# Both gated sums of the expert rows at the end of VectorE's step, and the gates' exponential behind two chunks of z

## The chip, the cores and the metric

The kernel runs on one core of one Trainium2 chip. The metric is the time of one execution on the device in microseconds; the time before is the median of three runs, 2060.5 us (2056.21 to 2061.59). Engines: TensorE (PE in the profile, PEld its weight loads), VectorE (DVE), ScalarE (ACT), GpSimd (POOL) and SyncE (SP, which issues the plain DMAs).

## What is computed

The reference is two blocks of a network over 8192 tokens (128 sequences of 64) of 128 numbers each:

```
x = x + tanh(g_xattn[0]) * L0_xattn(layernorm(x), ctx, ctx, ...)   # 16 heads, projections
x = x + tanh(g_ffn[0])   * L0_ffn(layernorm(x), ...)               # 8 experts, top 2, capacity 1280
x = x + tanh(g_xattn[1]) * L1_xattn(layernorm(x), ctx, ctx)        # 16 heads, band of 4, no projections
x = x + tanh(g_ffn[1])   * L1_ffn(layernorm(x), ...)               # 16 gated experts' q, k, v, o
```

In `L0_ffn` each token's two experts are run over gathered rows. What this document turns on is its last part: for each token, the two expert rows times their gates are added to the token's hidden state, and the sum is normalized:

```
out = zeros.at[tok].add(y * gate)
out = layer_norm(out + hidden_states, gamma, beta)
```

In `L1_ffn` each token has weights `rw` over 16 experts: a softmax over the gated logits that are above zero (its exponential is the gates' exponential of the title). The inputs of q, k and v are the token times `rw`, then causal attention over 128 tokens follows, and the output of each expert's o projection is weighted with `rw` and summed (z).

## The kernel before

The tokens lie in 64 tiles (T) of 128, one token a partition. The program has five parts, one after the other: a loop over the tiles for `L0_xattn` and the router, the routing (a search for thresholds on VectorE), the experts' matmuls over gathered rows (their results go to `expert_rows` in HBM), and then one loop over the tiles for all that is left: the experts' gated sums and their normalization, `L1_xattn` and `L1_ffn`. The change lies in this last loop.

Nothing plans that loop but the order in which it is written. Each engine has its own function `step(k, off)`, and `run_steps` calls it for the steps `off` = -4 to T + 4 (68): some steps written out at each end, those in the middle as a loop of two steps a turn. A step is a software pipeline: for the tile `off + lag` it does what belongs to that lag, and `has(lag)` says whether there is such a tile. `n` is the number of the step, `m = n - 3` (`E_LAG`) the tile whose L1_ffn is under way. The engines meet through counting semaphores alone: `after(engine, semaphore, count)` waits, `.then_inc` raises. An engine takes its instructions in the order written. `dve.drain()` lets VectorE finish what it has before the next instruction reads it.

VectorE's step (line 1098), in order:
- the first gated sum for tile `off + 4` (line 1109): `moe` = fetched row of slot 0 times its gate, plus `hres`; it waits for the fetched rows
- `maxima` (line 776) and `shift_scores` (line 781) of L1_xattn's scores, read from PSUM; `weigh` (line 1088), the xs product of 16 x 128 numbers a partition, from SBUF to SBUF
- the second gated sum (line 1121), into `moe2`, which raises `merged`
- statistics of two tiles (lines 1124, 1126), the attention's scores `sc` and their maximum (lines 1131, 1133)
- `norm_heads`: `rc` (line 817), which waits for TensorE's value products (`av`, line 1446), and `osb`; then the residual, the gates' logits, `rwz` (line 1157), `nomax` (line 1163), which raises `g_in`, the one-hot masks, `gpr` (line 1186), which waits for the gates' exponential (`g_ex`), and the normalizations (lines 1192 to 1199), which wait for GpSimd's `root`
- `keep_low_shares` (line 1094), four times: the low fp16 shares of xs, read from the PSUM banks that TensorE filled (`xsT`)
- the low half of `aoT` (line 1219), which waits for ScalarE's high half

TensorE's step (line 1609) begins, once VectorE has read the last of the four PSUM banks (`xsT_lo`), with the band product (line 1626) and the scores (line 1430), which `maxima` waits for; then, behind `ao_lo`, the transposes of the probabilities (line 1438), projections (line 1604, four times twelve), the value products (line 1446), the z products (line 1678), and the transposes of xs (line 1594), which need ScalarE to have read z from the same banks.

ScalarE's step (line 1342) has, behind the exponential of the attention (line 1385), `weight_outputs` in four chunks of four experts (line 1339: z from PSUM to SBUF, times `rwz`), with the gates' exponential (line 1390) behind the first chunk, and then the high shares of xs (line 1328) and the high half of `aoT` (line 1407).

GpSimd's step adds z's 16 experts up (lines 712, 715, 718, 724), takes the inverse roots (line 682), scales and adds the normalized sums to x (lines 688 to 692), and fetches the expert rows for tile `off + 6` with two indirect DMAs (line 675), once `merged` says that their buffer is free (two buffers).

Of the kernel before, what the change touches and what calls it, by code (L numbers as in the profile page):

```python
# [19 lines left out]
ALU = mybir.AluOpType  # L20
# [11 lines left out]
T = N // P  # L32
# [16 lines left out]
E_LAG = 3  # L49
# [14 lines left out]
def build(nc, x, ctx_in, g_xattn, g_ffn, Wq, bq, Wk, bk, Wv, bv, Wo, bo, Wr, br, W1, b1, W2, b2,  # L64
          gamma, beta, token_mask, sim_matrix, gates, q_proj, k_proj, v_proj, o_proj, out):
    with ExitStack() as stack:
# [64 lines left out]
        hres = sb("hres", [P, T, DM])  # L131
# [65 lines left out]
        gate = sb("gate", [P, T, 2])  # L197
# [214 lines left out]
        def tile(a, k, off):  # L412

            if k is None:
                return a[:, off]
            half = a[:, :, :].rearrange("p (k j) d -> p k j d", j=2)
            return half[:, bass.ds(k + off // 2, 1), off % 2, :].rearrange("p o d -> p (o d)")
# [10 lines left out]
        def run_steps(engine, first, last, before, behind, step, between=None, at=0):  # L428

            lo = -before  # L430
            hi = T - 1 - behind
            hi -= (hi - lo + 1) % 2
            turns = [0, (hi - lo + 1) // 2]
            if between:
                turns.insert(1, (at - lo) // 2)
            for s in range(first, lo):
                step(None, s)
            for start, end in zip(turns[:-1], turns[1:]):
                if start:
                    between()  # L440
                with engine.Fori(start, end) as k:
                    for j in range(2):
                        step(k, lo + j)
            for s in range(hi + 1, last + 1):
                step(None, s)
# [294 lines left out]
        def _(dve):  # L740
# [342 lines left out]
            def weigh(k, off):  # L1083

                i = number(k, off)
                after(dve, xsT_p, i * 4)
                after(dve, h_kept, T + i + 1)
                dve.tensor_tensor(xs[:, :, :], tile(hres, k, off).unsqueeze(1).broadcast_to([P, E1, DM]),  # L1088
                                  tile(rw, k, off).unsqueeze(2).broadcast_to([P, E1, DM]), ALU.mult).then_inc(xs_s, 1)

            def keep_low_shares(i, buffer, c):

                after(dve, xsT_s, i * 4 + c + 1)
                dve.scalar_tensor_tensor(xsT[:, buffer, 1, 4 * c:4 * c + 4, :].rearrange("p e t -> p (e t)"), psS[:, c, :], SHARE,  # L1094
                                         xsT[:, buffer, 0, 4 * c:4 * c + 4, :].rearrange("p e t -> p (e t)"),
                                         ALU.mult, ALU.subtract).then_inc(xsT_lo, 1)

            def step(k, off):
                n = number(k, off)

                def has(lag):
                    return k is not None or 0 <= off + lag < T

                m = n - E_LAG
                if has(4):

                    gt = tile(gate, k, off + 4)
                    dve.wait_ge(fetched_s[off % 2], (n + 4 - off % 2) * 16 + 32)
                    dve.scalar_tensor_tensor(moe[:, :], fetched[:, off % 2, 0, :], gt[:, 0:1], tile(hres, k, off + 4), ALU.mult, ALU.add)  # L1109
                if has(1):  # L1110
                    maxima(T + n + 1)
                dve.drain()  # L1112
                if has(1):
                    shift_scores(T + n + 1, (off + 1) % 2)
                if has(1 - E_LAG):
                    weigh(k, off - E_LAG + 1)
                if has(3):

                    after(dve, x2_s, 2 * n + 8)
                if has(4):  # L1120
                    dve.scalar_tensor_tensor(moe2[:, :], fetched[:, off % 2, 1, :], gt[:, 1:2], moe[:, :], ALU.mult, ALU.add).then_inc(merged, 1)  # L1121
                dve.drain()  # L1122
                if has(3):
                    dve.bn_stats(stats[:, 1, :], tile(xres, k, off + 3))
# [47 lines left out]
                if has(-1):  # L1172
                    dve.tensor_copy(ixf[:, :], ix8[:, 0:2])
                dve.drain()
                if k is not None or off <= T + 1:
                    dve.tensor_scalar(veps[:, 0:3], mv[:, :, 1], EPS, None, ALU.add).then_inc(variances, 1)  # L1176
                if has(-1):

# [5 lines left out]
                    dve.drain()  # L1184
                    after(dve, g_ex, n)
                    dve.tensor_tensor_reduce(gpr[:, :], gex[:, :], oneh[:, :], 1.0, 0.0, ALU.mult, ALU.add, gsum[:, :])
                if k is not None or off <= T + 1:
                    after(dve, roots, n + 5)
                if has(4):

# [22 lines left out]
                if has(1 - E_LAG):  # L1213
                    for c in range(2, 4):
                        keep_low_shares(m + 1, (off + 1 - E_LAG) % 2, c)
                if has(-1 - E_LAG):

                    after(dve, ao_s, m)
                    dve.scalar_tensor_tensor(aoT[:, 1, :], psT[:, 0:P], ao_scale[:, 0:1], aoT[:, 0, :],  # L1219
                                             ALU.mult, ALU.subtract).then_inc(ao_lo, 1)  # L1220
                dve.drain()

            run_steps(dve, -4, T + 4, -5, 4, step)

        @block.scalar
        def _(act):
# [115 lines left out]
            def step(k, off):  # L1342
# [3 lines left out]
                def has(lag):  # L1346
                    return k is not None or 0 <= off + lag < T
# [36 lines left out]
                    after(act, rwz_s, m - 1)  # L1384
                    act.activation(pr[:, :], sc[:, :], ACT.Exp, bias=scmax[:, 0:1], accum_out=scsum[:, :]).then_inc(pr_e, 1)
                if has(-2 - E_LAG):
                    weight_outputs(k, off - 2 - E_LAG, 0)
                if has(-1):
                    after(act, g_in, n)
                    act.activation(gex[:, :], relu[:, :], ACT.Exp, bias=nomax[:, 0:1]).then_inc(g_ex, 1)  # L1390
                if has(-2 - E_LAG):
                    for c in range(1, 4):
                        weight_outputs(k, off - 2 - E_LAG, c)
                if has(1 - E_LAG):
                    for c in range(2):
# [335 lines left out]
```

## Time and profile before

| | |
|---|---|
| median of three runs | 2060.5 us |
| the profiled execution, its own time | 2059.4 us |
| its span, first to last instruction | 2057.7 us |
| TensorE busy (matmul) | 1719.8 us, 84% |
| VectorE busy | 1497.0 us, 73% |
| ScalarE busy | 1168.2 us, 57% |
| GpSimd busy | 1009.9 us, 49% |
| mean granted TensorE clock | 0.926 |
| chain that ended last, largest shares | PE 37%, DVE 20%, DVEq 18%, ACT 11% |

The last loop begins at about 790 us and ends the program. "Busy" counts an instruction from its start to its end, also where it is held up in between. The share of the last chain says what was found on the way back from the last instruction; "DVEq" is VectorE's sequencer, waiting or working on registers.

### The profile page before, as it was taken

To read this page: it belongs to the slowest core of one execution; us is meant where nothing else is said; L and a number is where in the kernel's file an instruction comes from. 1 tells how busy PE (TensorE), PEld (TensorE's weight loads), DVE (VectorE), ACT (ScalarE), POOL (GpSimd) and SP (SyncE) were. 2 spreads that over 40 slices of the span, in tenths; PEclk is the share of its full clock that TensorE was granted. 3 is DMA by queue.
4 is the path that set the end of the run, shared out by engine and by line. 5 is a ranking of instruction groups with operands and counts; after the bars stand their busy time and mean duration, and the time that the engine had idled before them with its cause. 6 is when DMAs were issued, how large, how long until landed. Compare 5 with 4: busy or idle time off the path is not lost.

```text
span 2057.7 us, 53147 instructions
## 1 busy us (share of the span) xinstructions
PE 1719.8 (84%) x15277; PEld 1305.9 (63%) x15277; DVE 1497.0 (73%) x4591; ACT 1168.2 (57%) x3374; POOL 1009.9 (49%) x1504
## 2 busy tenths in 40 slices
PE   3977999960139884799999999999999999999996
PEld 2866888850028784666666666666666666666663
DVE  2777888867861113778888888888888888888762
ACT  2866888840003332346666666666666666666665
POOL 2322333320014444436666666666666666666455
PEclk9988999975559997699999999999999999999999
DMA  5000000000114562111011101110111011101000
GB/s 180 18 17 16 23 23 22 24 17 11 23 12 85 79 80 48 25 18 23 17 21 23 23 17 21 23 23 17 22 23 23 17 22 23 23 16 22 12 5 7
DMA packets 91187, 58.81 MB, mean 29 GB/s; under 512 B 16768, under 2 KB 82688, under 8 KB 91136
## 3 DMA queue, kind: packets, MB, share of 16 engines
q1 hardware_dynamic: 84480, 44.57, 7.5%
q0 software_dynamic: 6656, 13.64, 6.5%
q8 instruction: 22, 0.36, 0.1%
q14 instruction: 29, 0.24, 0.0%
HBM read 44.28 MB, written 13.89 MB: 28 GB/s over the span
## 4 chain that ended last, share of the span: by engine, by line
PE 37%; DVE 20%; DVEq 18%; ACT 11%; issue 9%; DMA 3%; POOL 1%; SPq 1%; ACTq 0%; POOLq 0%
PE psP L1604 8%; DVEq L1122 8%; ACT arena L1339 7%; PE psO L1446 7%; DVEq L1112 4%; PE psR L1438 4%; PE psS L1566 3%; DVE moe L1109 2%; PE psS L1430 2%; DVE moe L1121 2%; PE psS L1594 2%; ACT pT L1236 2%; PE psR L1576 2%; PE psO L1576 2%; DVE arena L936 2%
## 5 line engine op out<-in xcount | busy, mean ns | idle before, releaser
L1604 PE MATMUL psP<-w,xsT 128*128 128x384 f16 x3072 | 542.6, 327 | 2.3 <-ACT qkv L1353 2.3
L1604 PEld LDWEIGHTS psP<-w,xsT 128*128 128x128 f16 x3072 | 300.8, 98 | 186.1 <-issue 4.1
L1339 ACT ACTIVATE arena<-psS,rwz 128x128 f32<-128x128 f32 x1024 | 275.1, 387 | 11.9 <-PE psS L1678 8.1
L712 POOL TENSOR_TENSOR arena<-arena 128x512 f32<-128x512 f32 x192 | 247.8, 1291 | 36.2 <-POOL arena L712 20.8
L1446 PE MATMUL psO<-vx,pT 128*64 128x18 f32 x4096 | 240.8, 214 | 1.5 <-ACT pT L1236 1.4
L1236 ACT COPY pT<-psR 128x512 f32<-128x512 f32 x256 | 151.8, 593 | 151.6 <-PE psR L1438 151.6
L1446 PEld LDWEIGHTS psO<-vx,pT 128*64 128x64 f32 x4096 | 228.0, 141 | 5.3 <-issue 1.5
L659 POOL DMA_INDIRECT rows_in<-h_rows,token x80 | 75.7, 946 | 242.4 <-DVE token L1053 144.5
L682 POOL TENSOR_TENSOR root<-veps,powr 128x3 f32<-128x3 f32 x70 | 62.0, 885 | 260.8 <-DVE veps L1176 260.8
L1438 PE MATMUL psR<-ident,es 128*128 128x128 f32 x1024 | 170.9, 291 | 14.8 <-ACT pT L1236 13.6
L1678 PE MATMUL psS<-wo,aoT 128*128 128x512 f16 x768 | 178.5, 382 | 0.9 <-DVE aoT L1219 0.9
L776 DVE TENSOR_REDUCE mx<-psS 128x16 f32<-128x1024 f32 x128 | 156.0, 1219 | 21.4 <-PE psS L1430 14.9
L675 POOL DMA_INDIRECT fetched<-expert_rows,fetch_row x128 | 129.8, 1014 | 75.8 <-POOL fetch_row L671 53.4
L1094 DVE SCALAR_TENSOR_TENSOR xsT<-psS,xsT 128x512 f16<-128x512 f32 x256 | 159.0, 683 | 10.4 <-ACT xsT L1328 8.7
L781 DVE TENSOR_TENSOR es<-psS,mx 128x1024 f32<-128x1024 f32 x128 | 156.4, 1222 | 9.4 <-issue 8.6
L1594 PE MATMUL psS<-ident,arena 128*128 128x128 f32 x1024 | 145.5, 279 | 20.1 <-ACT arena L1339 20.0
L1088 DVE TENSOR_TENSOR arena<-hres,rw 128x2048 f32 (+1 forms) x64 | 155.0, 2422 | 0.6 <-issue 0.6
L1438 PEld LDWEIGHTS psR<-ident,es 128*128 128x128 f32 x1024 | 117.1, 145 | 51.4 <-ACT pT L1236 25.4
L715 POOL TENSOR_TENSOR arena<-arena 128x256 f32<-128x256 f32 x64 | 143.6, 2244 | 11.4 <-POOL arena L712 11.4
L1328 ACT ACTIVATE xsT<-psS 128x512 f16<-128x512 f32 x256 | 146.8, 695 | 0.1
L1594 PEld LDWEIGHTS psS<-ident,arena 128*128 128x128 f32 x1024 | 115.8, 142 | 43.6 <-ACT arena L1339 37.5
L1249 ACT ACTIVATE es<-es 128x1024 f32<-128x1024 f32 x128 | 135.7, 1060 | 6.2 <-DVE es L781 4.1
(300 smaller groups left out, 3387.4 us busy)
## 6 DMA issues: line engine op xcount, KB each, us to landing
ctok<-in_ctx_dram SPq DMA_DIRECT2D x128, 64.0 KB, 1.8
vdup<-in_ctx_dram SPq DMA_DIRECT2D x128, 64.0 KB, 3.2
expert_rows<-rows_out SPq DMA_DIRECT2D x40, 128.0 KB, 1.9
h_rows<-hres SPq DMA_DIRECT2D x32, 128.0 KB, 1.8
arena<-in_L_ffn_W_dram SPq DMA_DIRECT2D x16, 256.0 KB, 4.2
out_dram<-result SPq DMA_DIRECT2D x64, 64.0 KB, 2.4
fetched<-expert_rows,fetch_row POOLq DMA_INDIRECT x128, 3.5
rows_in<-h_rows,token POOLq DMA_INDIRECT x80, 4.2
```

Of the source, the lines that this page charges most:

```text
L712: pool.tensor_tensor(z[:, 0:4, :], z[:, 0:4, :], z[:, 4 * c:4 * c + 4, :], ALU.add).then_inc(z_half, 1)
L776: dve.tensor_reduce(mx[:, :].rearrange("p (g a) -> p g a", g=G), s4, AX.X, ALU.max)
L781: dve.tensor_tensor(es[:, buffer].rearrange("p g b (a k) -> p g (b a) k", k=SEQ), s4, mx[:, :].rearrange("p (g a) -> p g a", g=G).unsqueez ...
L1094: dve.scalar_tensor_tensor(xsT[:, buffer, 1, 4 * c:4 * c + 4, :].rearrange("p e t -> p (e t)"), psS[:, c, :], SHARE, xsT[:, buffer, 0, 4 * ...
L1122: dve.drain()
L1236: act.copy(pT[:, b].rearrange("p g k -> p (g k)"), psR[:, :]).then_inc(pT_sb, 1)
L1339: w = act.activation(z[:, e, :], psS[:, c, (e % 4) * DM:(e % 4 + 1) * DM], ACT.Copy, scale=rwz[:, off % 2, e:e + 1])
L1438: m = pe.transpose(psR[:, g * P:(g + 1) * P], es[:, buffer, g, b, :], ident[:, :])
L1446: m = pe.matmul(o_ps[b * SEQ:(b + 1) * SEQ, head:head + 3:2, :], pT[:, b, g, h * SEQ:(h + 1) * SEQ], vx[:, buffer, b, g, h, :, :], start=T ...
L1594: w = pe.transpose(psS[:, c, (e % 4) * P:(e % 4 + 1) * P], xs[:, e, :], ident[:, :])
L1604: w = pe.matmul(psP[:, 0:3 * DM], xsT[:, buffer, x_part, e, :], w16[:, w_part, e, :], start=(e == 0 and part == 0), stop=(e == E1 - 1 and ...
L1678: w = pe.matmul(psS[:, c, :], aoT[:, a_part, :], wo16[:, w_part, 4 * c:4 * c + 4, :], start=(part == 0), stop=(part == 2))
```

## The change

It edits the last loop alone. On VectorE both gated sums go to the end of the step, for tile `off + 5` instead of `off + 4`: the first in front of the low half of `aoT`, with a drain of its own behind it, the second behind it. The wait on `x2_s` goes ahead of the xs product, and the loop has one more step, -5, in which only these sums are done. On ScalarE the gates' exponential goes behind the second chunk of z instead of the first.

```diff
                 m = n - E_LAG
-                if has(4):
-
-                    gt = tile(gate, k, off + 4)
-                    dve.wait_ge(fetched_s[off % 2], (n + 4 - off % 2) * 16 + 32)
-                    dve.scalar_tensor_tensor(moe[:, :], fetched[:, off % 2, 0, :], gt[:, 0:1], tile(hres, k, off + 4), ALU.mult, ALU.add)
                 if has(1):
                     maxima(T + n + 1)
                 dve.drain()
                 if has(1):
                     shift_scores(T + n + 1, (off + 1) % 2)
+                if has(3):
+
+                    after(dve, x2_s, 2 * n + 8)
                 if has(1 - E_LAG):
                     weigh(k, off - E_LAG + 1)
-                if has(3):
-
-                    after(dve, x2_s, 2 * n + 8)
-                if has(4):
-                    dve.scalar_tensor_tensor(moe2[:, :], fetched[:, off % 2, 1, :], gt[:, 1:2], moe[:, :], ALU.mult, ALU.add).then_inc(merged, 1)
                 dve.drain()
...
-                if k is not None or off <= T + 1:
+                if k is not None or -4 <= off <= T + 1:
...
                 if has(1 - E_LAG):
                     for c in range(2, 4):
                         keep_low_shares(m + 1, (off + 1 - E_LAG) % 2, c)
+                if has(5):
+
+                    j = (off + 1) % 2
+                    gt = tile(gate, k, off + 5)
+                    dve.wait_ge(fetched_s[j], (n + 5 - j) * 16 + 32)
+                    dve.scalar_tensor_tensor(moe[:, :], fetched[:, j, 0, :], gt[:, 0:1], tile(hres, k, off + 5), ALU.mult, ALU.add)
+                    dve.drain()
                 if has(-1 - E_LAG):
 
                     after(dve, ao_s, m)
                     dve.scalar_tensor_tensor(aoT[:, 1, :], psT[:, 0:P], ao_scale[:, 0:1], aoT[:, 0, :],
                                              ALU.mult, ALU.subtract).then_inc(ao_lo, 1)
-                dve.drain()
-
-            run_steps(dve, -4, T + 4, -5, 4, step)
+                if has(5):
+                    dve.scalar_tensor_tensor(moe2[:, :], fetched[:, j, 1, :], gt[:, 1:2], moe[:, :], ALU.mult, ALU.add).then_inc(merged, 1)
+                dve.drain()
+
+            run_steps(dve, -5, T + 4, -5, 5, step)
...
                 if has(-2 - E_LAG):
-                    weight_outputs(k, off - 2 - E_LAG, 0)
+                    for c in range(2):
+                        weight_outputs(k, off - 2 - E_LAG, c)
                 if has(-1):
                     after(act, g_in, n)
                     act.activation(gex[:, :], relu[:, :], ACT.Exp, bias=nomax[:, 0:1]).then_inc(g_ex, 1)
                 if has(-2 - E_LAG):
-                    for c in range(1, 4):
+                    for c in range(2, 4):
                         weight_outputs(k, off - 2 - E_LAG, c)
```

VectorE, from the last low share of a step over the loop's turn into the next step, in the kernel before:

```order
L1094 SCALAR_TENSOR_TENSOR xsT<-psS,xsT 128x512
L1219 SCALAR_TENSOR_TENSOR aoT<-psT,ao_scale,aoT 128x128
L441 REGISTER_ALU
L441 COMPARE_AND_BRANCH
L1109 SCALAR_TENSOR_TENSOR moe<-fetched,gate,hres 128x128
L776 TENSOR_REDUCE mx<-psS 128x16
L781 TENSOR_TENSOR es<-psS,mx 128x1024
L1088 TENSOR_TENSOR arena<-hres,rw 128x2048
L1121 SCALAR_TENSOR_TENSOR moe<-fetched,gate,moe 128x128
L1124 BN_STATS stats<-xres 128x6
```

The first sum stands between the loop's turn and the maxima, the second between the xs product (`arena<-hres,rw`) and the statistics.

The same place in the changed kernel, whose lines are numbered a little differently:

```order
L1094 SCALAR_TENSOR_TENSOR xsT<-psS,xsT 128x512
L1214 ISA
L1214 SCALAR_TENSOR_TENSOR moe<-fetched,gate,hres 128x128
L1219 SCALAR_TENSOR_TENSOR aoT<-psT,ao_scale,aoT 128x128
L1222 ISA
L1222 SCALAR_TENSOR_TENSOR moe<-fetched,gate,moe 128x128
L441 REGISTER_ALU
L441 COMPARE_AND_BRANCH
L776 TENSOR_REDUCE mx<-psS 128x16
L781 TENSOR_TENSOR es<-psS,mx 128x1024
L1088 TENSOR_TENSOR arena<-hres,rw 128x2048
```

Both sums and their register instructions (`ISA`) now stand ahead of the loop's turn, around the low half of `aoT`, and the maxima come first behind it.

ScalarE, from the attention's exponential to the high shares of xs, in a step that is written out, before:

```order
L1385 ACTIVATE pr,scsum<-sc,scmax 128x128
L1339 ACTIVATE arena<-psS,rwz 128x128 x4
L1390 ACTIVATE gex<-relu,nomax 128x16
L1339 ACTIVATE arena<-psS,rwz 128x128 x12
L1328 ACTIVATE xsT<-psS 128x512 x2
```

and in the changed kernel:

```order
L1387 ACTIVATE pr,scsum<-sc,scmax 128x128
L1341 ACTIVATE arena<-psS,rwz 128x128 x8
L1393 ACTIVATE gex<-relu,nomax 128x16
L1341 ACTIVATE arena<-psS,rwz 128x128 x8
L1330 ACTIVATE xsT<-psS 128x512 x2
```

The gates' exponential (`gex`) now stands behind eight of the sixteen instructions on z instead of four.

## Rows read from the trace of the kernel before

**Rows 1.** Busy time by stretch: stretch, its length, each engine, clock, DMA share, GB/s

```profile
904.90:1897.30 992.40, 950.17 (x7847) 662.73 (x7846) 851.61 (x2386) 642.80 (x1959) 656.45 (x795) 1.00 0.10 21
```

**Rows 2.** VectorE's timeline, `rc` in five steps: start us, us, what, idle before

```profile
904.90 0.26 DVE L817 RECIPROCAL rc<-psO 128x16 f32<-128x16 f32 x1 [1.41 <-PE psO L1446]
...
1504.18 0.26 DVE L817 RECIPROCAL rc<-psO 128x16 f32<-128x16 f32 x1
...
1897.28 0.25 DVE L817 RECIPROCAL rc<-psO 128x16 f32<-128x16 f32 x1
...
1915.51 0.26 DVE L817 RECIPROCAL rc<-psO 128x16 f32<-128x16 f32 x1 [0.80 <-PE psO L1446]
...
1933.53 0.26 DVE L817 RECIPROCAL rc<-psO 128x16 f32<-128x16 f32 x1 [1.24 <-PE psO L1446]
```

**Rows 3.** Waits from 904.9 to 1897.3 us: us in total, times, longest us

```profile
DVE rc L817 <- PE psO L1446: 1.6, 2, 1.4
...
PE psS L1626 <- DVE xsT L1094: 22.5, 53, 0.5
...
ACT gex L1390 <- DVE nomax L1163: 48.7, 53, 1.0
```

**Rows 4.** Groups by form, 1088 to 1987 us: count, busy us, mean ns, idle before

```profile
L1109 DVE SCALAR_TENSOR_TENSOR moe<-fetched,gate,hres 128x128 f32<-128x128 f32 x44 | 67.9, 1542 | 27.5 <-issue 27.5
```

**Rows 5.** Timeline of the fill, 794 to 800 us: a fetch and a sum

```profile
795.76 0.94 POOL L675 DMA_INDIRECT fetched<-expert_rows,fetch_row  x1 [0.30 <-issue]
796.20 0.35 DVE L1109 SCALAR_TENSOR_TENSOR moe<-fetched,gate,hres 128x128 f32<-128x128 f32 x1 [8.01 <-DMA fetched<-expert_rows,fetch_row]
```

**Rows 6.** Timeline of VectorE around the end of a step, 1502 to 1534 us

```profile
1502.16 0.81 DVE L1121 SCALAR_TENSOR_TENSOR moe<-fetched,gate,moe 128x128 f32<-128x128 f32 x1
...
1508.40 0.17 DVE L1186 CUSTOM_DVE_ANT_0 gpr<-gex,oneh 128x16 f32<-128x16 f32 x1
...
1510.74 2.48 DVE L1094 SCALAR_TENSOR_TENSOR xsT<-psS,xsT 128x512 f16<-128x512 f32 x4
1513.62 0.35 DVE L1219 SCALAR_TENSOR_TENSOR aoT<-psT,ao_scale,aoT 128x128 f16<-128x128 f32 x1 [0.40 <-ACT aoT L1407]
1514.39 1.77 DVE L1109 SCALAR_TENSOR_TENSOR moe<-fetched,gate,hres 128x128 f32<-128x128 f32 x1 [0.43 <-issue]
1516.09 1.21 DVE L776 TENSOR_REDUCE mx<-psS 128x16 f32<-128x1024 f32 x1
1517.45 1.23 DVE L781 TENSOR_TENSOR es<-psS,mx 128x1024 f32<-128x1024 f32 x1 [0.16 <-issue]
1518.60 2.44 DVE L1088 TENSOR_TENSOR arena<-hres,rw 128x2048 f32 x1
...
1533.44 1.35 DVE L1109 SCALAR_TENSOR_TENSOR moe<-fetched,gate,hres 128x128 f32<-128x128 f32 x1 [0.85 <-issue]
```

**Rows 7.** Timeline of GpSimd at the same places: second fetch, first and third addition

```profile
1513.76 0.94 POOL L675 DMA_INDIRECT fetched<-expert_rows,fetch_row  x1 [0.30 <-issue]
1514.72 1.28 POOL L712 TENSOR_TENSOR arena<-arena 128x512 f32<-128x512 f32 x1
...
1517.61 1.27 POOL L712 TENSOR_TENSOR arena<-arena 128x512 f32<-128x512 f32 x1 [0.17 <-POOL arena L712]
...
1533.35 1.29 POOL L712 TENSOR_TENSOR arena<-arena 128x512 f32<-128x512 f32 x1
```

**Rows 8.** Timeline of TensorE: value products, band product, first transposes, value products after the loop

```profile
1501.83 1.83 PE L1446 MATMUL psO<-vx,pT 128*64 128x18 f32 x32
...
1513.46 0.60 PE L1626 MATMUL psS<-band,ident_bf 128*128 128x256 bf16 x4 [0.37 <-DVE xsT L1094]
...
1514.65 0.66 PE L1438 MATMUL psR<-ident,es 128*128 128x128 f32 x4
...
1913.63 1.83 PE L1446 MATMUL psO<-vx,pT 128*64 128x18 f32 x32
```

**Rows 9.** Timeline of ScalarE: three chunks of z behind the gates' exponential

```profile
1507.04 3.18 ACT L1339 ACTIVATE arena<-psS,rwz 128x128 f32<-128x128 f32 x12
```

More of the change, by code:

```diff
@@ L1186, in step @@
                     dve.tensor_tensor_reduce(gpr[:, :], gex[:, :], oneh[:, :], 1.0, 0.0, ALU.mult, ALU.add, gsum[:, :])
-                if k is not None or off <= T + 1:
+                if k is not None or -4 <= off <= T + 1:
                     after(dve, roots, n + 5)
```

## The prediction

> **What bounds the kernel now.** I read the table by stretch first, then the waits, then one step in order of time. The table of the stretch from 904.9 to 1897.3 us [rows 1] holds the 53 steady steps of the last layers' loop, half of the span: TensorE is busy for 950.2 of 992.4 us at full granted clock, VectorE for 851.6. Both are near the bound, so the question is which waits for the other. The starts of the first instruction of a step that reads the value products (`rc`, line 817) lie 992.38 us apart over 53 steps [rows 2], 18.72 us a step.
>
> The waits of that stretch [rows 3] show who waits. VectorE waits for TensorE's value products in 2 steps of 53; in the others it comes to `rc` late. TensorE waits 22.5 us for VectorE's low shares (line 1094) ahead of its band product. ScalarE waits 48.7 us (0.92 us a step) for the gates' input.
>
> Where VectorE loses its time is in the two gated sums: the first takes 1.54 us on average [rows 4] and the second 0.81 [rows 6], while the same instruction takes 0.35 us in the fill [rows 5]. The step's end shows why [rows 6, 7]: the first sum starts at 1514.39 and ends at 1516.16; GpSimd's addition of z starts at 1514.72 and ends at 1516.00. In the next step the sum starts at 1533.44, GpSimd's addition at 1533.35, and they end at 1534.79 and 1534.64. Each time the sum ends some 0.15 us behind GpSimd: it waits for it. The indirect fetch does not do that: in the fill a sum runs at 0.35 us wholly inside a fetch instruction [rows 5]. The Trainium skill, "SBUF — State Buffer", Who interferes with whom, says that a VectorE instruction with two SBUF inputs and a GpSimd instruction that reads SBUF exclude one another for the whole instruction, whichever starts first; the 1.77 and 1.35 us agree.
>
> **The step as two loops.** I call K the end of the low shares: 1510.74 + 2.48 = 1513.22 [rows 6]. Two chains close on `rc`.
>
> Chain 1, VectorE's own: K, then `aoT` low (ends 1513.97), first sum, maxima, shift, xs product (line 1088), second sum, statistics, `rc`. It sets the step now: `rc` is at 1504.18 [rows 2], one step after it K + 9.68.
>
> Chain 2, through TensorE: K, band product at 1513.46 [rows 8], scores, transposes, projections, value products, `rc`. The value products end at 1501.83 + 1.83 = 1503.66, so 0.52 us before `rc`. One step on they end at 1522.38, that is 8.92 us behind the band product's start. Where VectorE waits for them, `rc` starts 0.05 us after them or so (1913.63 + 1.83 = 1915.46, `rc` at 1915.51 [rows 2, 8]).
>
> **The change, part by part.**
> 1. First sum, from behind `aoT` low and the loop's turn to in front of `aoT` low, one tile ahead. There VectorE stood idle for 0.40 us between K and 1513.62 [rows 6], waiting for ScalarE. The sum, started at K, meets GpSimd's fetches (until 1514.70 [rows 7]) and not its additions, so I take 0.35 us. An added drain lies behind it, 0.15 to 0.2 us by the gap behind the drain ahead of the shift (1516.09 + 1.21 = 1517.30 to 1517.45 [rows 6]). `aoT` low then starts at about K + 0.5 against K + 0.40, ends at K + 0.85. TensorE needs it for its first transposes at 1514.65 = K + 1.43 [rows 8]: 0.5 us to spare, cost 0.
> 2. Second sum, from between xs product and statistics to behind `aoT` low: 0.35 us, K + 0.85 to K + 1.2, before GpSimd's addition at K + 1.50. Its semaphore lets GpSimd overwrite a fetched buffer; that comes earlier than before, cost 0. The sums now read one step less behind the fetch, whose instruction ends at 1514.70 [rows 7]: 17 us are left for it to land, and today's 18 to 36 show no wait in the steady steps. Cost 0.
> 3. Maxima then start at the later of the scores' end and K + 1.2 plus the drain (0.2) or, where the loop turns, up to the 0.85 us idle of today [rows 6]: K + 1.5 to K + 2.0. Now they start at 1516.09 = K + 2.87. With the second sum's 0.73 us gone as well, VectorE is ready for `rc` some 1.6 to 2.1 us sooner: 0.9 + 0.73 = 1.6, and 1.37 + 0.73 = 2.1.
> 4. The xs product reads two SBUF inputs itself, and starts 2.51 us after the maxima (1518.60 less 1516.09), so at K + 4.0 to K + 4.5. GpSimd's third addition runs from 1517.61 = K + 4.39 to K + 5.66 [rows 7]. At worst the product waits for its end and ends at K + 5.66 + 2.44 = K + 8.1; `rc` needs 1.21 us more (today from the second sum's end at 1502.97 to 1504.18), K + 9.31. Chain 2 asks for 0.24 + 8.92 + 0.05 = K + 9.21. Cost 0 to 0.1 us; I take 0.
> 5. The gates' exponential behind two chunks of z. ScalarE now does one chunk, waits 0.92 us for the gates' input, then does three chunks in 3.18 us [rows 9]. After it, the second chunk (a third of 3.18, 1.06 us) fills that wait, and the last chunk ends 0.8 to 0.9 us sooner. VectorE reads the exponential at 1508.40 [rows 6]; today it is there before 1507.04 + 0.1, where the next chunk starts, and the second chunk could hold it back to about 1507.4. So it is hidden, and its gain shortens ScalarE's and TensorE's part before `aoT`, whose high half ends 0.4 us after K today. K itself comes from VectorE alone (`rc` to K is 9.04 us with no wait for another engine over 0.3 us), so alone it gives little. Value: 0.
> 6. One more step in front (-5) does the first tile's sums where step -4 did; the fill's `rc` already waits for TensorE (1.41 us [rows 2]). Cost 0 to 1 us, taken as 0.
>
> **The sum.** Chain 1 falls by 1.6 to 2.1 us and stops binding; chain 2 sets the step. From K: 0.24 us to the band product, 8.92 to the value products' end, 0.05 to `rc`, 9.04 back to K: 18.25 us. The measured 18.72 less 18.25 is 0.47 us, times 53 steps 25 us. The step after the loop (18.23 us) gives 0.2, nothing else moves. The profiled execution took 2059.4 us, 1.1 below the median of the runs; 2059.4 - 25 = 2034 us, set against a median of 2060.5.
>
> **Bounds.** The nearest rows for a VectorE without these sums are after the loop: `rc` at 1915.51 and 1933.53 [rows 2], 18.02 us apart, and both waited for TensorE. That code is written out, without the register instructions that stand ahead of `rwz` and `rw` in the loop, which is why I don't take it. 0.70 us times 53 is 37 us: lower end 2022. The other bound is no gain, or a loss: below. [...]
>
> **Rivals.**
> - *Deeper gain* (0.10): with VectorE waiting at `rc`, the loop's register instructions around it are hidden too and the step nears 18.02: 2020 to 2026 us. For it: the step after the loop. Against it: those at `rwz` stand behind the wait.
> - *Part of it* (0.12): the xs product loses the port in each step and pushes `rc` over chain 2, or GpSimd's additions, pushed back by it, end at K + 9.4 and make ScalarE's first chunk late. 0.1 to 0.35 us of 0.47 are left: 2041 to 2054 us.
> - *Locked out, no gain* (0.10): the second sum doesn't get the port before GpSimd's addition, or the fetch blocks as the addition does. Then it ends at K + 2.8, maxima start at K + 3.1 to K + 3.5, and `rc`, 6.16 us later (4.95 to the xs product's end, 1.21 on), is ready at K + 9.3 to K + 9.7, or some tenths later where the xs product meets another addition; today it is K + 9.68: 2055 to 2065 us. For it: at 1514.39 the sum started 0.33 us before GpSimd's addition and still waited for all of it. Against it: it would start 0.6 us before it.
> - *Slower* (0.08): the first sum itself is held as long as today, 1.77 us. Then `aoT` low ends at K + 1.77 + 0.1 + 0.35 = K + 2.2, and TensorE, which took its transposes up at K + 1.43, stands for 0.8 us a step. 18.25 + 0.8 = 19.05, 0.33 over today, times 53 is 17 us: 2077 us. It decides from a first sum of 1.45 us on (K + 1.43 and the gain's 0.47, less the 0.45 of drain and `aoT` low). It needs GpSimd's additions to start 1.5 us earlier against VectorE than now, and their order behind the fetches speaks against that.
> - The change might not do what it says; the order of instructions shows both sums moved, so I give it nothing.
>
> **The numbers.** My case has 0.60, 2027 to 2041 us. Range for 8 in 10: from the deeper case to the middle of the partial one and a little over, 2021 to 2052. A difference under 0.3% (6 us) can't be told from none: faster 0.60 + 0.10 + 0.12 = 0.82, same 0.10, slower 0.08.
>
> **What would show it.** Right: both sums at 0.35 us at K, beside the fetches; `rc` waiting for TensorE's value products in nearly all steps, 18.25 us apart; TensorE's wait ahead of the band product left or grown, since K still comes from VectorE; ScalarE's wait for the gates' input gone. Wrong: a sum over 1 us; TensorE's first transposes waiting for `aoT` low; a step under 18.0 us, which would say that `rc` to K is not fixed.

## The result, and the profile after

The changed kernel takes 2029.76 us (median of four, 2026.03 to 2032.94) against 2058.36 us before in the same comparison: the ratio is 0.986, 95% interval 0.9832 to 0.9888, a gain of 28.6 us where 25 were forecast. The profiled execution took 2026.96 us, its span is 2024.9.

The table of the steady stretch, the 53 steps from 900.9 to 1864.9 us (columns as in [rows 1]):

```profile
900.90:1864.90 964.00, 928.49 (x7845) 664.36 (x7844) 765.00 (x2385) 640.71 (x1961) 657.03 (x794) 1.00 0.11 22
```

The same steps took 992.38 us before. VectorE is busy for 86.6 us less though it does the same work: an instruction counts as busy while it is held up, and the two sums are held no more. TensorE is busy for 928.5 of 964 us.

The waits between 904.9 and 1870 us, to be set beside [rows 3]:

```profile
DVE rc L817 <- PE psO L1449: 71.7, 53, 1.4
...
PE psS L1629 <- DVE xsT L1094: 35.1, 53, 1.2
```

VectorE now waits for the value products in each of the 53 steps, 1.35 us a time, where it did in 2. ScalarE's 48.7 us for the gates' input are gone from the list. TensorE's wait ahead of the band product grew from 22.5 to 35.1 us.

The sums' groups by form, 1088 to 1860 us, beside [rows 4]:

```profile
L1222 DVE SCALAR_TENSOR_TENSOR moe<-fetched,gate,moe 128x128 f32<-128x128 f32 x43 | 16.3, 379 | 0.0
...
L1214 DVE SCALAR_TENSOR_TENSOR moe<-fetched,gate,hres 128x128 f32<-128x128 f32 x43 | 14.4, 334 | 0.0
```

0.33 and 0.38 us on average against 1.54 and 0.81. The second sum had been held too, at the end of a chain of two holds. These are rows of the kernel before:

```profile
1499.80 2.44 DVE L1088 TENSOR_TENSOR arena<-hres,rw 128x2048 f32 x1
1500.27 2.56 POOL L715 TENSOR_TENSOR arena<-arena 128x256 f32<-128x256 f32 x1 [0.18 <-POOL arena L712]
```

The xs product ran until 1502.24, and GpSimd's fourth addition, which takes 0.73 us elsewhere, until 1502.83. The second sum, started at 1502.16, ended at 1502.97, 0.14 us behind that addition.

One step of the changed kernel in order of time, all engines, with most rows left out:

```profile
1501.16 0.26 DVE L817 RECIPROCAL rc<-psO 128x16 f32<-128x16 f32 x1 [1.33 <-PE psO L1449]
...
1501.82 2.17 ACT L1341 ACTIVATE arena<-psS,rwz 128x128 f32<-128x128 f32 x8 [1.46 <-PE psS L1681]
...
1503.84 0.35 ACT L1393 ACTIVATE gex<-relu,nomax 128x16 f32<-128x16 f32 x1
...
1504.04 2.22 ACT L1341 ACTIVATE arena<-psS,rwz 128x128 f32<-128x128 f32 x8
...
1506.15 1.09 ACT L1330 ACTIVATE xsT<-psS 128x512 f16<-128x512 f32 x2
...
1507.28 0.34 DVE L1202 TENSOR_SCALAR rw<-gpr,grec 128x16 f32 x1 [0.19 <-issue]
...
1507.53 2.47 DVE L1094 SCALAR_TENSOR_TENSOR xsT<-psS,xsT 128x512 f16<-128x512 f32 x4
...
1509.92 0.33 DVE L1214 SCALAR_TENSOR_TENSOR moe<-fetched,gate,hres 128x128 f32<-128x128 f32 x1
...
1510.33 0.61 PE L1629 MATMUL psS<-band,ident_bf 128*128 128x256 bf16 x4 [0.62 <-DVE xsT L1094]
1510.34 0.35 DVE L1219 SCALAR_TENSOR_TENSOR aoT<-psT,ao_scale,aoT 128x128 f16<-128x128 f32 x1
1510.61 0.39 DVE L1222 SCALAR_TENSOR_TENSOR moe<-fetched,gate,moe 128x128 f32<-128x128 f32 x1
1510.67 0.94 POOL L675 DMA_INDIRECT fetched<-expert_rows,fetch_row  x1 [0.30 <-issue]
...
1511.52 0.66 PE L1441 MATMUL psR<-ident,es 128*128 128x128 f32 x4
1511.64 1.27 POOL L712 TENSOR_TENSOR arena<-arena 128x512 f32<-128x512 f32 x1
1511.66 1.22 DVE L776 TENSOR_REDUCE mx<-psS 128x16 f32<-128x1024 f32 x1 [0.66 <-PE psS L1433]
...
1514.19 2.33 DVE L1088 TENSOR_TENSOR arena<-hres,rw 128x2048 f32 x1
...
1514.54 3.11 POOL L712 TENSOR_TENSOR arena<-arena 128x512 f32<-128x512 f32 x1 [0.17 <-POOL arena L712]
...
1517.34 1.83 PE L1449 MATMUL psO<-vx,pT 128*64 128x18 f32 x32
...
1519.39 0.26 DVE L817 RECIPROCAL rc<-psO 128x16 f32<-128x16 f32 x1 [1.41 <-PE psO L1449]
```

K, the end of the low shares, is now 1507.53 + 2.47 = 1510.00. Read from there: the first sum runs at once, `aoT` low ends at K + 0.69, long before TensorE's transposes at K + 1.52. The second sum starts at K + 0.61 and is through at K + 1.00, 0.64 us before GpSimd's addition. The maxima wait for the scores and start at K + 1.66 (K + 2.87 before). The xs product comes first this time, and GpSimd's third addition is the one that is held: 3.11 us instead of 1.27. Then VectorE waits 1.41 us for the value products. The steps are 18.23 and 18.11 us long in turn, 18.19 on average over the 53.

### The profile page after: what moved, and what is told of

Same layout as the page of the kernel before. It is cut to its first block, busy times and chain, and to the rows that moved or that the text cites. A ratio compares the mean times of both kernels' runs of the same rounds, so it can differ in the third digit from the quotient of the medians.

```text
span 2024.9 us, 53194 instructions
## 1 busy us (share of the span) xinstructions
PE 1695.2 (84%) x15277; PEld 1306.1 (65%) x15277; DVE 1411.5 (70%) x4591; ACT 1165.3 (58%) x3374; POOL 1006.8 (50%) x1504
## 4 chain that ended last, share of the span: by engine, by line
PE 55%; DVE 19%; issue 8%; DVEq 7%; ACT 4%; DMA 3%; POOL 2%; SPq 1%; POOLq 0%; ACTq 0%
PE psP L1607 14%; PE psO L1449 11%; PE psR L1441 7%; PE psS L1433 4%; DVE xsT L1094 3%; PE psS L1569 3%; DVEq L1215 2%; PE psS L1681 2%; ACT pT L1238 2%; PE psS L1629 2%; DVE arena L936 2%; PE psR L1579 2%; PE psO L1579 2%; DMA rows_in<-h_rows,token 2%; ACT arena L1341 1%
## 5 line engine op out<-in xcount | busy, mean ns | idle before, releaser
L712 POOL TENSOR_TENSOR arena<-arena 128x512 f32<-128x512 f32 x192 | 341.7, 1780 | 36.1 <-POOL arena L712 20.8
L659 POOL DMA_INDIRECT rows_in<-h_rows,token x80 | 75.7, 946 | 238.7 <-DVE token L1053 144.2
L1330 ACT ACTIVATE xsT<-psS 128x512 f16<-128x512 f32 x256 | 141.4, 619 | 0.1
L1597 PE MATMUL psS<-ident,arena 128*128 128x128 f32 x1024 | 131.0, 275 | 1.0 <-DVE arena L1088 0.6
L1681 PEld LDWEIGHTS psS<-wo,aoT 128*128 128x128 f16 x768 | 70.8, 99 | 80.2 <-issue 4.0
```

The lines of the kernel that those rows point to most:

```text
L712: pool.tensor_tensor(z[:, 0:4, :], z[:, 0:4, :], z[:, 4 * c:4 * c + 4, :], ALU.add).then_inc(z_half, 1)
L1597: w = pe.transpose(psS[:, c, (e % 4) * P:(e % 4 + 1) * P], xs[:, e, :], ident[:, :])
L1681: w = pe.matmul(psS[:, c, :], aoT[:, a_part, :], wo16[:, w_part, 4 * c:4 * c + 4, :], start=(part == 0), stop=(part == 2))
```

## The experiments

"Step" is the distance from `rc` to `rc`, averaged over the same 53 steps of the profiled execution: 18.72 us before, 18.19 in the changed kernel. All times are medians (of four or five executions, of two for e9 and e10), compared with the kernel before, which took 2056.65 us beside e1 to e4, 2058.04 beside e5 to e8 and 2059.9 beside e9 and e10.

**e1, the sums' move alone.** The changed kernel with ScalarE's part undone:

```diff
                 if has(-2 - E_LAG):
-                    for c in range(2):
-                        weight_outputs(k, off - 2 - E_LAG, c)
+                    weight_outputs(k, off - 2 - E_LAG, 0)
                 if has(-1):
                     after(act, g_in, n)
                     act.activation(gex[:, :], relu[:, :], ACT.Exp, bias=nomax[:, 0:1]).then_inc(g_ex, 1)
                 if has(-2 - E_LAG):
-                    for c in range(2, 4):
+                    for c in range(1, 4):
                         weight_outputs(k, off - 2 - E_LAG, c)
```

> The changed kernel with the gates' exponential back behind the first chunk of z: the sums' move alone. My theory: it holds nearly the whole gain. The step (from rc to rc) stays set by TensorE's value products, as in the changed kernel (18.17 us against 18.72 before); at most the 0.1 us that VectorE's low shares waited for ScalarE in the kernel before come back, so 18.17 to 18.30 us a step, 24 to 29 us under the kernel before. Rival: the exponential's place is half of the gain; then the step is 18.4 us or more and the gain 15 us or less.

2033.74 us, ratio 0.9893 (0.9875 to 0.9911), 22.9 us under the kernel before; step 18.33 us. So the sums alone take 0.40 of the 0.53 us, a little less than expected, and the exponential's place the last 0.14. Where those lie is seen on the timeline of e1:

```profile
1482.36 0.26 DVE L817 RECIPROCAL rc<-psO 128x16 f32<-128x16 f32 x1 [1.41 <-PE psO L1448]
...
1488.20 1.16 ACT L1330 ACTIVATE xsT<-psS 128x512 f16<-128x512 f32 x2
...
1488.55 0.33 DVE L1202 TENSOR_SCALAR rw<-gpr,grec 128x16 f32 x1 [0.19 <-issue]
1488.91 2.48 DVE L1094 SCALAR_TENSOR_TENSOR xsT<-psS,xsT 128x512 f16<-128x512 f32 x4
```

`rc` to K is 9.03 us, as in the kernel before; in the changed kernel it is 8.84. Of these 0.19 us, 0.11 lie right ahead of the low shares: they start 0.36 us behind the start of `rw` here and 0.25 there (1507.28 to 1507.53). ScalarE's first high share, by my estimate half of the row's 1.16 or 1.09 us, is done at about 1488.8 here, just ahead of the low shares, and at about 1506.7 there, long before them. So the low shares waited for it, though no row lists so short a wait. The other 0.08 us lie between `rc` and `rw`, and what they are is not shown.

**e2, the exponential's move alone**, on the kernel before (the diff of e1 the other way round).

> The kernel before with the gates' exponential behind two chunks of z and nothing else. My theory: no change within 3 us. aoT may come up to 0.4 us sooner, but the first sum behind it then only waits longer for the end of GpSimd's addition, which sets the maxima's start: step 18.72 to 18.65, the first sum's mean rises from 1.54 us. Rival: ScalarE's chain sets the step in the kernel before, and the step falls by 0.2 us or more (over 10 us).

2038.33 us, ratio 0.9913 (0.9897 to 0.993): 18.3 us faster. My theory said nothing would change; it fell. The steps are 18.73 and 18.02 us long in turn. Two neighbouring steps of e2 show why, VectorE and GpSimd:

```profile
1497.62 0.33 DVE L1219 SCALAR_TENSOR_TENSOR aoT<-psT,ao_scale,aoT 128x128 f16<-128x128 f32 x1
...
1498.38 0.35 DVE L1109 SCALAR_TENSOR_TENSOR moe<-fetched,gate,hres 128x128 f32<-128x128 f32 x1 [0.42 <-issue]
...
1499.34 1.27 POOL L712 TENSOR_TENSOR arena<-arena 128x512 f32<-128x512 f32 x1
...
1517.17 1.56 DVE L1109 SCALAR_TENSOR_TENSOR moe<-fetched,gate,hres 128x128 f32<-128x128 f32 x1 [0.85 <-issue]
1517.29 1.27 POOL L712 TENSOR_TENSOR arena<-arena 128x512 f32<-128x512 f32 x1
```

With `aoT` sooner, the first sum starts 0.96 us ahead of GpSimd's addition in the step without the loop's turn, and is free; in the step with the turn it starts 0.12 us ahead and is held to the addition's end, as before. Its mean falls to 0.97 us. So the port works as I said, but I took "held" as given, where 0.4 us on another engine decide it.

**e3, no sums at all.** The first sum and its drain are left out, and in place of the second stands `dve.tensor_copy(moe[:, 0:2], gt[:, 0:2]).then_inc(merged, 1)`; `moe2` is set to one once, ahead of the loop. The result then lacks the experts' part.

> The changed kernel without both gated sums (the experts' rows are fetched but not added; a two-element copy raises the semaphore in their place), so block 2 is left out of the result. My theory: the sums cost nothing any more where they now stand, since VectorE waits 1.37 us at rc in each step: step 18.1 to 18.2 us, the same as the changed kernel within 3 us, and VectorE's wait at rc grows to some 2 us. Rival: the two sums and their drain still push the low half of aoT or the maxima on TensorE's path: the step falls by 0.1 us or more, 5 us in all.

2027.78 us, ratio 0.9864 (0.9848 to 0.9881), step 18.18 us: the changed kernel's time. Where they now stand, the two sums cost nothing. But VectorE's wait at `rc` did not grow to 2 us, as I had expected. Its waits in e3 from 904.9 to 1870 us:

```profile
DVE rc L818 <- PE psO L1448: 71.7, 53, 1.4
DVE mx L777 <- PE psS L1432: 50.9, 53, 1.2
```

The wait at `rc` is the same 71.7 us. What VectorE saves it waits ahead of the maxima for the scores, 50.9 us against 33.0 in the changed kernel.

**e4, GpSimd's additions ahead of its fetches.** The changed kernel with

```diff
+                if k is not None or 0 <= off - SUM_LAG + 1 < T:
+                    combine(k, off - SUM_LAG + 1)
                 if k is not None or 0 <= off + 6 < T:
                     fetch(k, off + 6)
...
-                if k is not None or 0 <= off - SUM_LAG < T:
-                    combine(k, off - SUM_LAG)
                 if k is not None or off <= T + 1:
                     step(k, off)
+                elif 0 <= off - SUM_LAG + 1 < T:
+                    combine(k, off - SUM_LAG + 1)
...
-            run_steps(pool, -4, T - 1 + SUM_LAG, -SUM_LAG, 6, step_both)
+            run_steps(pool, -4, T - 2 + SUM_LAG, -SUM_LAG, 6, step_both)
```

> The changed kernel with GpSimd's additions of z ahead of its two fetches instead of behind them: same work, other neighbours for the sums. By the port theory GpSimd's additions (1.27 us each, back to back) now run when the first sum wants to start: it takes 1 us or more instead of 0.34, the low half of aoT comes at K + 1.5 to K + 1.9, the second sum is held too, and TensorE's first transposes (K + 1.4) wait for it: step 18.3 to 18.8 us, 5 to 30 us slower than the changed kernel. Rival: the sums were slow in the kernel before for their place on VectorE (behind the loop's turn and the register instructions), not for the port: then both stay at 0.34 to 0.39 us and the time does not change.

2047.58 us, ratio 0.9957 (0.9943 to 0.9972), step 18.53 us: two thirds of the gain are lost and VectorE's program is the same. The groups by form in e4 (1088 to 1860 us), and one row of TensorE's timeline:

```profile
L1216 DVE SCALAR_TENSOR_TENSOR moe<-fetched,gate,hres 128x128 f32<-128x128 f32 x42 | 52.1, 1241 | 0.0
L1224 DVE SCALAR_TENSOR_TENSOR moe<-fetched,gate,moe 128x128 f32<-128x128 f32 x42 | 45.5, 1083 | 0.0
```

```profile
1500.54 0.65 PE L1443 MATMUL psR<-ident,es 128*128 128x128 f32 x4 [0.24 <-DVE aoT L1221]
```

The sums are slow by their neighbour on GpSimd and not by their place on VectorE. The held first sum makes the low half of `aoT` late, and TensorE's first transposes wait for it.

**e5, both sums behind `aoT` low.** The changed kernel with the block of `aoT` low ahead of the first sum and its drain; nothing is added.

> The changed kernel with the low half of aoT ahead of both sums instead of between them. The first sum then starts at K + 0.8 instead of K, the second, a drain later, at K + 1.25 to K + 1.35, some 0.3 us ahead of GpSimd's first addition (K + 1.6). By the runs so far a sum that starts 0.33 us ahead of the addition is held for all of it, one that starts 0.96 us ahead is not. So the port theory expects the second sum at 1.3 to 1.7 us on average (the first stays at 0.35), the maxima at K + 3 and VectorE's wait at rc down from 1.37 us to near 0: step 18.2 to 18.5 us, 1 to 15 us slower than the changed kernel. Rival: only the first sum's place ahead of the loop's turn mattered; both stay at 0.35 us and the time does not change.

2068.57 us, ratio 1.0046 (1.003 to 1.0063): slower than the kernel before, and far outside what I expected; step 18.89 us. One step of e5:

```profile
1501.32 0.34 DVE L1219 SCALAR_TENSOR_TENSOR moe<-fetched,gate,hres 128x128 f32<-128x128 f32 x1
...
1501.85 2.09 DVE L1222 SCALAR_TENSOR_TENSOR moe<-fetched,gate,moe 128x128 f32<-128x128 f32 x1 [0.18 <-issue]
...
1502.51 1.27 POOL L712 TENSOR_TENSOR arena<-arena 128x512 f32<-128x512 f32 x1
...
1504.52 1.23 DVE L776 TENSOR_REDUCE mx<-psS 128x16 f32<-128x1024 f32 x1 [0.58 <-issue]
...
1508.13 0.35 ACT L1383 COPY qkT<-psT 128x256 f32<-128x256 f32 x1
...
1508.54 0.49 PE L1665 MATMUL psT<-qkT 128*128 128x128 f32 x2 [0.62 <-ACT qkT L1383]
```

The second sum starts 0.66 us ahead of the addition and is held for 2.09 us. The first is free. What I had not priced is what follows: the maxima start at 1504.52 instead of some 1502.8 (less the 1.74 us of the hold), so ScalarE's long exponential of the scores and its copy `qkT` behind it come late for TensorE. TensorE's wait for `qkT`, which the changed kernel does not have, is in the waits of e5 (1088 to 1860 us), for its weight loads and its matmuls:

```profile
PEld psT L1665 <- ACT qkT L1383: 33.3, 40, 1.2
...
PE psT L1665 <- ACT qkT L1383: 17.8, 40, 0.8
```

**e9 and e10, the edge.** The changed kernel with two (e9) or five (e10) copies of 16 numbers ahead of the second sum:

```diff
                 if has(5):
+                    for q in range(2):
+                        dve.tensor_copy(prn[:, 16 * q:16 * q + 16], iota16[:, :])
                     dve.scalar_tensor_tensor(moe2[:, :], fetched[:, j, 1, :], gt[:, 1:2], moe[:, :], ALU.mult, ALU.add).then_inc(merged, 1)
```

> The changed kernel with two copies of 16 numbers ahead of the second sum, which delay it by some 0.15 us (it then starts some 0.85 us ahead of GpSimd's first addition instead of 1.0). The runs so far put the edge between 0.66 us (held) and 0.85 us (free): the second sum stays under 0.45 us and the step at 18.2 us, within 3 us of the changed kernel. Rival (no edge but a chance that falls off slowly): a part of the second sums is held, its mean is 0.6 us or more.

> The changed kernel with five such copies ahead of the second sum, a delay of some 0.35 us (start some 0.65 us ahead of the addition). By the edge all second sums of the steady steps are held until the addition's end: mean about 2.0 us, maxima at K + 3, step 18.4 to 18.9 us, 10 to 35 us slower than the changed kernel, though only 0.4 us of work were added a step where VectorE waits 1.37 us. Rival: VectorE's wait at rc swallows the 0.35 us and nothing changes.

e9: 2033.81 us, ratio 0.9872 (0.9844 to 0.9901), step 18.19 us, nothing lost that can be told. e10: 2076.71 us, ratio 1.0081 (1.0051 to 1.011), step 18.95 us, slower by 43 us than e9 and by 17 than the kernel before, which is more than I had expected. First e9, then e10, VectorE and GpSimd:

```profile
1516.48 0.34 DVE L1224 SCALAR_TENSOR_TENSOR moe<-fetched,gate,moe 128x128 f32<-128x128 f32 x1
...
1517.34 1.28 POOL L712 TENSOR_TENSOR arena<-arena 128x512 f32<-128x512 f32 x1
```

```profile
1508.00 2.05 DVE L1224 SCALAR_TENSOR_TENSOR moe<-fetched,gate,moe 128x128 f32<-128x128 f32 x1
...
1508.61 1.29 POOL L712 TENSOR_TENSOR arena<-arena 128x512 f32<-128x512 f32 x1
```

0.86 us ahead of the addition the sum takes 0.34 us, 0.61 us ahead it takes 2.05. It is an edge: five small copies instead of two cost 43 us.

**e6 to e8, what sets the step now.** If the step is `rc` to K on VectorE and K to `rc` through TensorE, work taken out of the first half should come back in full. e6 moves the two aggregates that don't need `rc` (of `stats` 1 and 0) ahead of it, into VectorE's wait. e7 moves the low shares ahead of three instructions that nothing near needs, and on GpSimd the fetch ahead of the norm, which waits for the squares:

```diff
+                if k is not None or 0 <= off + 6 < T:
+                    fetch(k, off + 6)
                 if k is not None or 0 <= off < T:
...
-                if k is not None or 0 <= off + 6 < T:
-                    fetch(k, off + 6)
...
-                dve.drain()
-                if has(-1):
-                    dve.reciprocal(grec[:, :], gsum[:, :])
-                if has(0):
-
-                    dve.tensor_tensor_reduce(hsq[:, :], hn[:, :], hn[:, :], 1.0, 1e-12, ALU.mult, ALU.add, squares[:, 0:1]).then_inc(squares_s, 1)
-                dve.drain()
-                if has(-1):
-                    dve.tensor_scalar(tile(rw, k, off - 1), gpr[:, :], grec[:, 0:1], None, ALU.mult)
                 if has(1 - E_LAG):
                     for c in range(2):
...
                 if has(1 - E_LAG):
                     for c in range(2, 4):
                         keep_low_shares(m + 1, (off + 1 - E_LAG) % 2, c)
+                dve.drain()
+                if has(-1):
+                    dve.reciprocal(grec[:, :], gsum[:, :])
+                if has(0):
+
+                    dve.tensor_tensor_reduce(hsq[:, :], hn[:, :], hn[:, :], 1.0, 1e-12, ALU.mult, ALU.add, squares[:, 0:1]).then_inc(squares_s, 1)
...
-                    dve.drain()
+                dve.drain()
...
                     dve.scalar_tensor_tensor(aoT[:, 1, :], psT[:, 0:P], ao_scale[:, 0:1], aoT[:, 0, :],
                                              ALU.mult, ALU.subtract).then_inc(ao_lo, 1)
+                if has(-1):
+                    dve.tensor_scalar(tile(rw, k, off - 1), gpr[:, :], grec[:, 0:1], None, ALU.mult)
```

e8 has both.

> The changed kernel with the two aggregates of the statistics that do not depend on rc moved ahead of rc, into VectorE's wait of 1.37 us there. Theory of the chain (rc to K on VectorE, K to rc through TensorE): each instruction taken out of rc to K shortens the step by its 0.07 us, so the step falls from 18.19 by 0.1 to 0.2 us, 5 to 11 us in all. Rival: rc to K is set by ScalarE's high shares (their first comes 0.7 us ahead of K's chain now), then nothing changes.

> The changed kernel with the low shares ahead of the reciprocal, the squares and rw (0.85 us between xn and the low shares), and on GpSimd the fetches ahead of the inverse norm, which now has to wait longer for the squares. Theory of the chain: K comes 0.6 to 0.7 us sooner, until ScalarE's high shares set it; the step falls to 17.5 to 17.7 us, 25 to 37 us less than the changed kernel. Rival: the low half of aoT, the maxima or GpSimd's sum of z, which all come later against K, take back half or more: 17.8 us a step or more, under 20 us.

> Both of the last two edits together. If ScalarE's high shares set K once the squares are out of the way, the aggregates add nothing (the same as the late squares alone within 3 us); if VectorE still does, another 0.1 to 0.2 us a step, 5 to 11 us.

e6: 2024.98 us, ratio 0.9831 (0.9813 to 0.9848), step 18.12 us, 0.08 less a step, where 0.1 to 0.2 had been expected: seen in the profile and at the edge of what the medians tell. e7: 1995.15 us, ratio 0.969 (0.9674 to 0.9707), step 17.65 us, 0.54 less: the best kernel here, 63 us under the kernel before. What was moved is 0.84 us of VectorE's way in the changed kernel (1506.69 to 1507.53 in the step shown above). e8: 1996.1 us, ratio 0.9694 (0.9677 to 0.971), step 17.62 us: the aggregates add nothing on top. The table of a stretch in e7 says what is left:

```profile
1088.00:1860.00 772.00, 767.14 (x6477) 549.04 (x6475) 650.66 (x1970) 529.72 (x1623) 541.86 (x654) 1.00 0.11 22
```

TensorE is busy for 767.1 of 772 us, and on the same stretch for 743.7 in the changed kernel. The low shares now wait for ScalarE 24 times in that stretch (6.2 us in all), which is in keeping with e8, where the aggregates gave nothing.

## Why the prediction was right, and where it was not

The forecast was 2034 us, 25 less than the profiled execution before; the comparison gave 28.6 less. The two parts of the step, averaged over the 53 steps of each profile, say where each change acts:

| | `rc` to K, us | K to next `rc`, us |
|---|---|---|
| the kernel before | 9.00 | 9.72 |
| e2, the exponential alone | 8.88 | 9.51 |
| e1, the sums alone | 9.03 | 9.30 |
| the changed kernel | 8.89 | 9.30 |
| e3, no sums | 8.88 | 9.30 |
| e4, additions first | 8.89 | 9.64 |
| e5, sums behind `aoT` | 8.93 | 9.96 |
| e10, five copies | 8.99 | 9.96 |
| e7, low shares sooner | 8.29 | 9.35 |

The sums' place acts almost wholly behind K. The exponential's place acts ahead of K, and in e2 on both sides. Point by point:

- *Chain 1 gives way to chain 2*: shown. VectorE waits for the value products in all steps, and without the sums (e3) the time is the same. The step was forecast at 18.25 us and is 18.19. The four pieces, forecast and measured in the two kinds of step: K to band product 0.24 (0.33, 0.24), band product to the value products' end 8.92 (8.84, 8.83), to `rc` 0.05 (0.22, 0.13), `rc` to K 9.04 (8.84, 8.90). Chain 2 was put 0.09 us too short and `rc` to K 0.15 us too long on average (9.04 was the longer of the two kinds of step), and the errors cancel in part: that the step came out within 0.06 us is partly luck.
- *Both sums at 0.35 us beside the fetches*: right in the result, 0.33 and 0.38. But by my own sum the second would have started at K + 0.85, 0.65 us ahead of the addition, and e5 and e10 show that it would have been held there, so that it came out right is luck. It started at K + 0.61 and 1.03 us ahead, since the first sum overlapped the low shares, the drain cost 0.09 us and the addition came at K + 1.64. The argument "it would start 0.6 us before it" in the rival "locked out" was thus worth nothing. That rival was also priced too low: held, the second sum makes the kernel slower than before (2068.6 and 2076.7 us), not 2055 to 2065, since the late maxima reach TensorE through ScalarE's `qkT`. And the 1.77 us did not agree in every way with the Trainium skill, "SBUF — State Buffer", Who interferes with whom, by which the later of the two is blocked: by the profile that sum had started 0.33 us ahead of the addition, and it was the sum that waited.
- *The exponential's place, value 0*: the step of the prediction that failed. It was put at 0 and is worth 0.14 us a step on top of the sums' move (7 us in the loop) and 0.34 us alone (18 us). The reason given, that K comes from VectorE alone, overlooked that the first low share waits for ScalarE by a tenth of a microsecond; and "it alone gives little" overlooked that `aoT` 0.4 us sooner lets the first sum past the port in every second step.
- *The xs product, cost 0*: right. In the step shown it came first at the port and GpSimd paid.
- *One more step in front, cost 0 to 1 us*: not seen. From `rc` of step 0 to step 5 the kernel before took 80.0 us and the changed one 75.7; the runs above lie between 72.6 and 83.0, e3 at 77.0 and e9 at 78.3. In the kernel before TensorE's granted clock was 0.90 from 865 to 882 us, in the changed one 1.00. Whether the change has a part in that stays open; the median's gain does not need it, as the 53 steps give 28.3 us.
- *The rival "slower"*: its mechanism was made in e4. The first sum took 1.24 us, and the kernel lost 0.34 us a step (18 us in the loop) and stayed faster than before, as a point of decision at 1.45 us would have it. By the prediction's sum for the first sum alone it would be 1.24 + 0.45 - 1.43 = 0.26 us; in e4 the second sum was held too.

## What to carry to other kernels

Where a VectorE instruction is much longer than its twin elsewhere in the program, look for the GpSimd instruction that ends just before it. The cure here was a place between GpSimd's additions, not less work: without the sums the kernel is no faster (e3). Such a place has an edge. Here one small sum that starts 0.61 or 0.66 us ahead of its neighbour instead of 0.86 turns a gain of 1.3% into a loss of 0.5 to 0.8%, so measure how far ahead the instruction starts and not only that it runs free. And once an engine waits at one point of its step, cut the way from that point to where the next engine is released: in e7, 0.84 us of work that went behind the release gave 0.54 us a step, and TensorE is now nearly full.

## What had not been expected of the hardware

- A VectorE instruction with two SBUF inputs is held by a GpSimd addition that, by the profile, starts after it would have ended: starts 0.86, 0.96 and 1.03 us ahead were free, 0.61 and 0.66 us were held, each at a length of 0.35 us. The edge is sharp. In e5 sums up to 0.69 us ahead were held, and this one of e10, 0.68 us ahead, was free:

```profile
940.71 0.94 POOL L675 DMA_INDIRECT fetched<-expert_rows,fetch_row  x1 [0.30 <-issue]
...
940.98 0.34 DVE L1224 SCALAR_TENSOR_TENSOR moe<-fetched,gate,moe 128x128 f32<-128x128 f32 x1
...
941.66 1.29 POOL L712 TENSOR_TENSOR arena<-arena 128x512 f32<-128x512 f32 x1
```

It began 0.27 us behind the start of GpSimd's second fetch; the held ones of e5 and e10 began 0.28 us or more behind it, with the addition next in GpSimd's queue. In the fill a sum 0.44 us behind a fetch's start was free with no addition next, and the first sum of the changed kernel is free 0.60 us behind the start of the first fetch. So the fetch alone does not hold it. What takes the port that early is not shown: the addition may reach for it before its recorded start, and by the profile's own note spans on GpSimd are rough.
- The xs product does hold a fetch. In e4, where it meets the first of GpSimd's two fetches in every steady step, that fetch takes 2.57 or 3.03 us in turn instead of 1.05:

```profile
1522.87 2.28 DVE L1090 TENSOR_TENSOR arena<-hres,rw 128x2048 f32 x1
1523.05 3.03 POOL L675 DMA_INDIRECT fetched<-expert_rows,fetch_row  x1 [0.85 <-POOL fetch_row L671]
```

The Trainium skill, "SBUF — State Buffer", Who interferes with whom, takes `tensor_tensor` to leave descriptor generation alone. This case does not agree: the fetch ended 0.93 us behind the product, which had started first, and 0.94 us is what the second fetch takes in full. The fetch also takes its row numbers from SBUF, and no run tells whether it is that reading which waits. No sum of the steady steps waited for the late fetch.
